# Re-ordered image end with contiguous read slots, and a second norm taken from centred output weights

### Which function is being tuned?

```
h = concat([patches(x) @ W.T + b + pos, txt])         # 36 image + 32 text tokens, width 256
y = layernorm(h)
q, k, v = split(y @ Wqkv.T); q, k = l2norm(q), l2norm(k)        # 16 heads of 16
a, b = sigmoid(y @ Wg.T + bg), sigmoid(y @ Wb.T + bb)
S = a (S - b (S k) k^T) + b v k^T ;  o = S q           # one step per token, in order
h = h + o @ Wout.T
z = layernorm(h)
comb = softmax(z @ router) at its two largest of 8, renormalised
h = h + sum_e comb_e * (silu(z @ w1_e) @ w2_e)
      + sigmoid(z @ gate_w) * ((silu(z @ g) * (z @ u)) @ shared_down)
```

### Which lines change?

Read slots that VectorE reduces are laid out with the summed index innermost; those that TensorE sums keep their order. GpSimd waits only for the state of its chunk before it writes them. 14 of the warming matmuls ahead of the second image sum go, those ahead of the turn go from 14 to 8, and a few are added at the start. The output weights are loaded as before and replaced on ScalarE by (mean of the row) minus (weight), the means being kept; the attention product then gives the negative of the centred update, which is subtracted from the first norm's centred h (`attended`), and the means come from four products side by side with it (`attended_means`), added back for the residual. The image parts sit earlier among the text chunks, the first output-weighting part of VectorE one gap group earlier (`WEIGHTS_AT`), and the fourth text chunk's keys come from PSUM.

```diff
-CELL_FROM = {(0, 0): 0, (0, 1): 0, (0, 2): 0, (1, 0): 0, (1, 1): 1}
-CELLS_AT = {(0, 2): (0, 1), (0, 5): (0, 2), (0, 8): (1, 0), (1, 3): (1, 1)}
+CELLS_AT = {(0, 2): (0, 1), (0, 5): (0, 2), (0, 8): (1, 0), (1, 2): (1, 1)}
-WARM = 9
-WARM_SUMS, WARM_OUT, WARM_TURN, WARM_NORM = 14, 14, 3, 5
+WARM_PIECE, WARM_MEAN = (9, 2, 3), 2
+WARM_OUT, WARM_TURN, WARM_NORM = 8, 3, 5
-PREPARE_PLAN = (1, 3, 3, 2, 2, 2, 1, 1, 2)
-ACT_PLAN = (1, 1, 1, 3, 4, 2, 1, 1)
-POOL_PLAN = (2, 3, 1, 0, 0, 1, 0, 0)
+PREPARE_PLAN = (1, 3, 3, 2, 2, 2, 1, 0, 3)
+ACT_PLAN = (0, 1, 3, 4, 2, 1, 1, 0)
+POOL_PLAN = (5, 1, 0, 0, 0, 1, 0, 0)
-WEIGHTS_AT = ((6, 3), (6, 4), (7, 0))
+WEIGHTS_AT = ((6, 0), (6, 3), (6, 4))
...
+        def read_slots(i, c):
+            flat = read[:, c].rearrange("p x r k -> p (x r k)")
+            if c < SUM_END[i]:
+                return flat.rearrange("p (x r k) -> p r k x", r=ROWS, k=C)
+            return flat.rearrange("p (r k x) -> p r k x", r=ROWS, k=C)
...
+            def attended_means(i):
+                matmuls(bank[4][:, 0:TOK[i]],
+                        [(mean_w[:], h[i][:, d, :]) for d in range(KD)]
+                        + [(wo_mean[:, n:n + 1].to_broadcast([P, P]), o_heads[i][:, n]) for n in range(TURNS)], pe_mean)
...
             output_sums(0, 0)
             pe.wait_ge(k_in, LANES_DONE[1])
-            warm(WARM_SUMS)
             output_sums(0, 1)
             warm(WARM_OUT)
             heads_turned(0)
             warm(WARM_TURN)
             attention_out(0)
-            warm(WARM_NORM)
-            means(1, 0)
+            attended_means(0)
             warm(WARM_NORM)
             variances(1, 0)
...
             attention_out(1)
+            attended_means(1)
             for n in range(DOWN_BEFORE + 1, E):
                 down(n)
-            means(1, 1)
             down(E)
...
+            def output_weight_means():
+                act.wait_ge(ld_out, 16)
+                for n in range(TURNS):
+                    act.activation(sq[n][:].rearrange("p k t -> p (k t)")[:, 0:D], wo[:, n], ACT.Copy, scale=1.0 / D,
+                                   accum_out=wo_mean[:, n:n + 1]).then_inc(act_wmean, 1)
+            def output_weights_centred():
+                for n in range(TURNS):
+                    act.wait_ge(act_wmean, TURNS)
+                    act.activation(wo[:, n], wo[:, n], ACT.Identity, scale=-1.0, bias=wo_mean[:, n:n + 1])\
+                       .then_inc(act_centred, 1)
...
+                if c == SUMS[0][0][1]:
+                    output_weight_means()
+                    output_weights_centred()
...
-            todo = [lambda: heads_turned(0), lambda: squares(1, 0), lambda: deviations(0), lambda: hidden(0), lambda: hidden(1),
+            heads_turned(0)
+            todo = [lambda: deviations(0), lambda: hidden(0), lambda: hidden(1),
...
+                if c == 1:
+                    squares(1, 0)
...
-                    if g < sum(CHUNKS) - 1:
-                        pool.wait_ge(dve_prod, g)
-                    else:
-                        pool.wait_ge(dve_S, g + 1)
+                    pool.wait_ge(dve_S, g + 1)
...
-                        if first and g < sum(CHUNKS) - 1:
-                            pool.wait_ge(dve_terms, g + 1)
...
+            def attended(i):
+                dve.wait_ge(pe_wout, i + 1)
+                dve.tensor_tensor(xc[i][:], xc[i][:], blocks(7, i), ALU.subtract).then_inc(dve_xc, 1)
             def residual(i):
-                dve.wait_ge(pe_wout, i + 1)
-                dve.tensor_tensor(h1[i][:], blocks(7, i), h[i][:], ALU.add).then_inc(dve_h1, 1)
+                t = TOK[i]
+                dve.wait_ge(pe_mean, norm_no(1, i) + 1)
+                dve.wait_ge(dve_xc, norm_no(1, i) + 1)
+                dve.tensor_tensor(h1[i][:], xc[i][:], bank[4][:, 0:t].unsqueeze(1).to_broadcast([P, KD, t]), ALU.add)\
+                   .then_inc(dve_h1, 1)
...
-            spread([lambda: outputs(0, 7), lambda: outputs(0, 8)], [(0, 8, 1), (1, 0, 0)])
-            parts = ([lambda: residual(0), lambda: centred(1, 0), lambda: variance(1, 0), lambda: normalised(0),
+            spread([lambda: outputs(0, 7), lambda: outputs(0, 8)], [(0, 8, 1), (0, 8, 2)])
+            parts = ([lambda: attended(0), lambda: residual(0), lambda: variance(1, 0), lambda: normalised(0),
                       *(lambda e=e: scaled(0, e) for e in range(EARLY[0]))] + routing(0))
-            spread(parts, [(1, 1, 2), (1, 1, 4), (1, 2, 1), (1, 2, 4), (1, 3, 0), (1, 3, 1)]
-                   + ([(1, 3, 2)] * 3 + [(1, 3, 3)] * 4 + sorted(free(1, 4) * 3))[:len(parts) - 6])
+            spread(parts, [(1, 0, 1), (1, 0, 3), (1, 0, 4), (1, 1, 1), (1, 1, 3), (1, 1, 4)]
+                   + ([(1, 2, 0)] * 3 + [(1, 2, 1)] * 4 + sorted(free(1, 2, range(2, 5)) * 2 + free(1, 3) * 3))[:len(parts) - 6])
```

More of the change, by code:

```diff
@@ L172, in fused_block @@
         wo = sb("wo", [P, TURNS, D])
+        wo_mean = sb("wo_mean", [P, TURNS])
         wr = sb("wr", [P, KD, E + 1])
@@ L315, in fused_block @@
         (act_sq, act_rstd, act_k, act_q, act_v, k_in, v_in, q_in, act_ksq, act_qsq, act_lane_rstd, act_guard, act_cells, act_root, act_tanh, act_gate, act_neg,
-         act_decay, act_sums, act_turned, act_t9, act_hs, act_h1) = (
+         act_decay, act_sums, act_turned, act_t9, act_hs, act_h1, act_wmean, act_centred) = (
             sem(n) for n in ("act_sq", "act_rstd", "act_k", "act_q", "act_v", "k_in", "v_in", "q_in", "act_ksq", "act_qsq", "act_lane_rstd",
                              "act_guard", "act_cells", "act_root", "act_tanh", "act_gate", "act_neg", "act_decay", "act_sums", "act_turned", "act_t9",
-                             "act_hs", "act_h1"))
+                             "act_hs", "act_h1", "act_wmean", "act_centred"))
         (pool_const, pool_rstd, pool_kkp, pool_qkp, pool_gam, pool_beta, pool_xv, pool_xk, pool_solve, pool_X,
@@ L424, in matmuls, with means @@
                     mm.then_inc(done, 1)
[L426 to L432, removed]
+            def means(i):
+                if i == 0:
                     pe.wait_ge(dve_h, 1)
@@ L435, in means @@
                     pe.wait_ge(ld_txt, 16)
-                matmuls(stats(phase, i)[:, 0:TOK[i]], [(mean_w[:], src[:, d, :]) for d in range(KD)], pe_mean)
+                matmuls(stats(0, i)[:, 0:TOK[i]], [(mean_w[:], h[i][:, d, :]) for d in range(KD)], pe_mean)
+            def attended_means(i):
+                matmuls(bank[4][:, 0:TOK[i]],
+                        [(mean_w[:], h[i][:, d, :]) for d in range(KD)]
+                        + [(wo_mean[:, n:n + 1].to_broadcast([P, P]), o_heads[i][:, n]) for n in range(TURNS)], pe_mean)
             def variances(phase, i):
@@ L576, in output_sums @@
                 elif i:
-                    pe.wait_ge(act_turned, i)
+                    pe.wait_ge(dve_h1, i)
                 matmuls(bank[4][:, 0:(b - a) * ROWS * C].rearrange("p (n x) -> p n x", n=b - a),
@@ L597, in attention_out @@
                 pe.wait_ge(act_turned, i + 1)
-                if i == 0:
-                    pe.wait_ge(ld_out, 16)
+                pe.wait_ge(act_centred, TURNS)
                 for blk in range(KD):
@@ L671, in last_up @@
                 if n < len(LAST_BANKS):
+                    if LAST_BANKS[n] == 4:
+                        pe.wait_ge(dve_h1, TILES)
                     if n == 0:
@@ L713, in _ @@
             pe.wait_ge(dve_const, 1)
-            warm(WARM)
             for n in range(PIECES):
+                warm(WARM_PIECE[n])
                 pe.wait_ge(ld_patch[n], 16)
@@ L724, in _ @@
                         mm.then_inc(pe_patch, 1)
-            means(0, 0)
-            means(0, 1)
+            warm(WARM_MEAN)
+            means(0)
+            means(1)
             pe.wait_ge(dve_xc, 1)
@@ L1120, in read_out @@
                     for first in (0, DH // 2):
-                        pool.memset(read[:, 0, first:first + DH // 2], 0.0).then_inc(pool_read, 1)
+                        pool.memset(read_slots(0, 0)[:, :, :, first:first + DH // 2], 0.0).then_inc(pool_read, 1)
                 else:
-                    if g < sum(CHUNKS) - 1:
-                        pool.wait_ge(dve_prod, g)
-                    else:
-                        pool.wait_ge(dve_S, g + 1)
+                    pool.wait_ge(dve_S, g + 1)
                     if c == GROUPS[i][grp][0] or g == 1:
@@ L1131, in read_out @@
                         dims = slice(first, first + half)
-                        if first and g < sum(CHUNKS) - 1:
-                            pool.wait_ge(dve_terms, g + 1)
[L1134 to L1138, removed]
+                        shape = [P, ROWS, C, half]
+                        pool.tensor_tensor(read_slots(i, c)[:, :, :, dims],
+                                           S[:, g, :, dims].unsqueeze(2).to_broadcast(shape),
+                                           qdec[i][:, c, dims].rearrange("p j k -> p k j").unsqueeze(1).to_broadcast(shape),
```

(33 more changed lines are left out.)

### What did one profiled run look like?

The page is one execution under the profiler, slowest core; times in us unless marked ns, Lnnn a source line. Parts: engine busy times, 40 slices in busy tenths (PEclk is TensorE's granted clock), DMA queues, the critical chain, the costliest instruction groups (busy, mean ns, idle before and its releaser), DMA issues.

```text
span 124.3 us, 3197 instructions; the slowest of 8 cores (121.4 to 124.3 us)
## 1 busy us (share of the span) xinstructions
PE 98.3 (79%) x1244; PEld 92.0 (74%) x1244; DVE 88.7 (71%) x217; ACT 36.4 (29%) x105; POOL 60.6 (49%) x124
## 2 busy tenths in 40 slices
PE   6968999985400059999999994999395999899991
PEld 6946889984300059999999994989294999799880
DVE  1005485699979999799988999999499722573351
ACT  4000562897531231141231165242000110442100
POOL 3000263499879999974986744350499201000000
PEclk9999999999995555899999999999999999999999
DMA  3994000000239999800000000017000001000001
GB/s 96 225 263 168 5 5 0 5 3 5 80 99 264 277 365 289 327 5 0 0 0 5 0 0 3 0 32 189 0 0 0 0 5 47 0 0 0 5 0 42
DMA packets 3578, 8.73 MB, mean 70 GB/s; under 512 B 620, under 2 KB 2540, under 8 KB 3308
## 3 DMA queue, kind: packets, MB, share of 16 engines
q1 hardware_dynamic: 2444, 7.17, 19.3%
q10 hardware_dynamic: 1120, 1.37, 3.9%
HBM read 8.25 MB, written 0.28 MB: 69 GB/s over the span
## 4 chain that ended last, share of the span: by engine, by line
PE 37%; DVE 15%; POOL 11%; DMA 7%; issue 5%; ACT 1%; POOLq 0%; ACTq 0%; DVEq 0%; SPq 0%
PE bank L422 25%; PE bank L711 6%; DMA wq_room<-comb_d 6%; POOL read L1134 5%; PE bank L663 4%; DVE terms L1401 3%; DVE S L1408 3%; DVE W L1389 2%; POOL read L1142 2%; POOL heads_room L1151 2%; DMA comb_d<-comb 1%; POOL X L369 1%; POOL pool_room L362 1%; PE bank L590 1%; DVE x L1235 1%
## 5 line engine op out<-in xcount | busy, mean ns | idle before, releaser
L422 PE MATMUL bank<-read,cst 128*128 128x128 f32 (+1 forms) x120 | 16.6, 307 | 12.2 <-POOL read L1142 12.2
L1134 POOL TENSOR_TENSOR read<-S,qdec 128x256 f32<-128x256 f32 x32 | 20.7, 657 | 11.2 <-DVE terms L1401 8.3
L422 PEld LDWEIGHTS bank<-read,cst 128*128 128x128 f32 x120 | 16.4, 223 | 12.3 <-issue 12.3
L711 PE MATMUL bank<-mean_w 128*128 128x128 f32 x100 | 14.3, 304 | 1.1 <-DVE mean_w L1199 1.1
L711 PEld LDWEIGHTS bank<-mean_w 128*128 128x128 f32 x100 | 13.5, 217 | 1.2 <-DVE mean_w L1199 1.1
L1031 POOL TENSOR_TENSOR rstd<-vare,minus_half 72x2 f32<-72x2 f32 (+1 forms) x4 | 2.5, 630 | 22.7 <-DVE vare L1229 22.7
L1408 DVE TENSOR_REDUCE S<-terms 128x128 f32<-128x640 f32 x16 | 13.0, 814 | 0.3
L422 PE MATMUL bank<-x,wu 128*128 128x144 f32 (+1 forms) x80 | 10.9, 287 | 2.1 <-ACT heads_room L945 1.6
L1389 DVE TENSOR_REDUCE W<-prod 128x32 f32<-128x544 f32 x16 | 11.4, 710 | 1.3 <-ACT prod L905 1.1
L422 PEld LDWEIGHTS bank<-x,wu 128*128 128x128 f32 x80 | 10.2, 190 | 2.8 <-ACT heads_room L945 1.9
L663 PE MATMUL bank<-heads_room,wd 128*128 128x144 f32 x64 | 9.2, 294 | 3.6 <-DVE heads_room L1503 2.1
(11 more groups left out here) (142 smaller groups left out, 186.9 us busy)
## 6 DMA issues: line engine op xcount, KB each, us to landing
wu<-w_up SPq DMA_DIRECT2D x1, 2048.0 KB, 11.2
wd<-w_down SPq DMA_DIRECT2D x1, 2048.0 KB, 18.1
wq_room<-comb_d SPq DMA_DIRECT2D x1, 648.0 KB, 7.0
patch_room<-w_patch ACTq DMA_DIRECT2D x2, 256.0 KB, 4.5
wsu<-w_shared_up SPq DMA_DIRECT2D x1, 512.0 KB, 12.0
patch_room<-patches SPq DMA_DIRECT2D x3, 144.0 KB, 5.6
wq_room<-w_qkvg ACTq DMA_DIRECT2D x1, 320.0 KB, 8.3
wq_room<-w_qkvg SPq DMA_DIRECT2D x1, 256.0 KB, 8.5
```

The lines of the kernel that those rows point to most:

```text
L422: mm = pe.matmul(dst, l, r, start=(n == 0), stop=(n == len(pairs) - 1))
L711: pe.matmul(bank[3][:, 0:P], mean_w[:], mean_w[:], start=True, stop=True)
L1134: pool.tensor_tensor(read[:, c, dims], S[:, g, :, dims].rearrange("p r j -> p j r").unsqueeze(3) .to_broadcast([P, half, ROWS, C]), qdec[i ...
```

### How long did it take before?

| | |
|---|---|
| median of 3 runs | 126.05 us (125.9 to 128.06) |
| profiled execution: time, span of its slowest core | 126.21 us, 124.3 us |
| spans of its cores | 121.4 to 124.3 us |
| busy: PE / DVE / ACT / POOL | 98.3 / 88.7 / 36.4 / 60.6 us |
| granted TensorE clock, 3.1 us slices | 0.9 to 37 us, 0.5 from 37 to 50 us, 0.8, then 0.9 to the end |
| L1355, output reduction of one chunk, 640 elements a lane, read at a stride, x6 | 1,261 ns mean |
| L1408, reduction to S, 640 elements a lane, read in order, x16 | 814 ns mean |
| L1134 and L1142, read-out products of GpSimd | 657 and 439 ns mean |

### What was predicted before the run?

TensorE is nearly gapless with the text's up and down products from about 102.5 us, so the gain is how much sooner they begin: 2.5 less 0.5, so 2 us, giving 124.0 us, range 122.3 to 125.8.

### What happened to the run time?

New time over old: 1.0217, so slower.

The changed kernel takes 128.93 us (median of 10 runs), the kernel before 126.08 us beside it: ratio 1.0217, 95% interval 1.0187 to 1.0247. It is slower by 2.8 us, outside the predicted range.

The account below looks back on a forecast made before the run.

Parts of the forecast that it names:

- the image's attention product: End of the image on TensorE: with fewer warming matmuls ahead of it, it comes about 4 us earlier.
- new ones for the image parts: VectorE's chain among the text chunks: new waits for the image parts, some 1 to 2 us.
- GpSimd's weighted values: Text's down products: the values TensorE waited 1.46 us for at 95.43 come about 2 us sooner.
- 0.81 us for a reduction: VectorE's output reductions: 0.4 us saved on each, if they take the 0.81 us of the S reduction.
- 1.3 us off the last three: VectorE's three output reductions at 93.22 shorten by 1.3 us.
- the 1.60 us wait for the routing weights: VectorE in the text strand: it loses its 1.60 us wait for the routing weights' load.
- 0.68 us for the product that had taken 1.65: VectorE's product at 71.29: loses most of the 1 us by which it exceeds its usual 0.69.
- The added means: TensorE ahead of the text's ups: the attended means cost 0.5 us more.
- the load of the routing weights: Between image and last products: unchanged at 7.01 us, landing near 85 us instead of 88.5.
- the routing weights 4.2 us sooner than before: End of the image strand: the routing weights leave about 3.5 us sooner, after VectorE's one or two waits.
- the text's up products begin 2.5 us sooner: Last products on TensorE: net gain 2.5 less 0.5, so 2 us.
- The strongest way to slower: Clock falls back: second image sum 7 instead of 4.6 us, end near 128.8; chance of over 2% slower 0.05.

### Why was the prediction wrong?

**The main cause.** The prediction was 124.0 us; the kernel took 128.93. GpSimd's read-out products were rewritten to walk rows, steps and dimensions, with the summed dimension innermost, so that VectorE could reduce contiguous slots. In that order a 256-element product takes at least 816 ns on the slowest core instead of 621, and a 128-element one 455 instead of 398, in every chunk. With the old loop order of the products put back (and that of two memsets, 0.25 us each) and everything else of the change kept, the kernel took 123.14 us, a ratio to before of 0.9734 (0.9668 to 0.98): the order costs 5.8 us. With only the products changed to another order that also keeps the four steps innermost, it took 123.89 us, 5.0 less than the changed kernel. With the new slots and order alone in the kernel before, it took 130.94 us, 4% slower. From both sides the cause is the same and larger than the loss.

**The step that failed.** The prediction put the image's attention product "about 4 us earlier", because the fillers (warming matmuls) ahead of the second sum go and those ahead of the turn shrink, and it took the products that both must wait for at their old lengths. It priced VectorE's new read of the slots, and put GpSimd's new write of them at nothing without a reason, though the diff rewrites both. With 816 ns products, TensorE waited 2.60 us for GpSimd just where the fillers had been, on the slowest core. On core 3, whose clock was full there in both kernels, the turn, which stands just ahead of the attention product, moved from 62.50 to 61.65 us, 0.85 us and not 4; in the changed kernel with the old order it moved to 59.39, 3.1 us.

**The same cause on VectorE, and the way to the end.** The prediction had VectorE's chain lose a few waits and gain 1 to 2 us of new ones for the image parts. It didn't foresee waits for GpSimd: 0.89 and 1.20 us ahead of the two last image reductions on the slowest core. The product of the second text chunk stood at 66.87 us instead of 63.01 on core 3; with the old order it was at 64.61, so 2.3 us of the delay are the order's; the other 1.6 us stay with the old order too, where the parts moved ahead of it are the same. Behind it the long products cost VectorE again: three short instructions of the routing took 0.56, 0.52 and 0.81 us, where they take 0.15, 0.17 and 0.52 with the old order, and each ended within 0.03 us of the GpSimd product that ran beside it. The rows show that they end together; what holds them they don't show. By the fifth text chunk the chain was 3.5 us later than with the old order. The prediction also had GpSimd's weighted values, for which TensorE waits ahead of its later down products, "about 2 us sooner". On core 3 TensorE went on with them at 94.79 us, 1.1 us later than before (93.67), and with the old order at 90.75, 2.9 us sooner. From there TensorE had no gap to the text's up products, which began at 102.36 us instead of 100.80, and at 98.32 with the old order. The span followed: 124.2 us changed, 122.6 before, 120.1 with the old order.

**What was right.** VectorE's own terms were: 0.81 us for a reduction (measured 0.809), 1.3 us off the last three (3.62 to 2.26), the 1.60 us wait for the routing weights gone, 0.68 us for the product that had taken 1.65. The added means put 0.4 us on TensorE's work ahead of the text's ups (0.5 forecast). One term was mis-sized without harm: the load of the routing weights, forecast unchanged at 7.01 us, took 3.8 us on the slowest core (3.7 to 5.6 over the cores, where the kernel before had 5.3 to 7.0), and TensorE and VectorE had no wait for it. Without the longer products the plan holds: in the changed kernel with the old order, core 3 has the routing weights 4.2 us sooner than before (3.5 forecast), the text's up products begin 2.5 us sooner (2 forecast), and the kernel takes 123.14 us. The forecast of 124.0 was in effect one of that kernel.

**The rival that came in part.** The strongest way to slower was a clock lost through fewer fillers, with a second sum of 7 us and a time near 128.8. That this time almost fits is luck; the reason fits only partly. On three of eight cores the granted clock read 0.72 over 56 to 62 us, the second sum took 6.30 us instead of 4.67 on a core at full clock, and those three were the longest of that run, 126.3 to 126.8 us against at most 125.2. So the lost clock explains about 1.6 us of the slowest core's time. But with the fillers put back, 14 ahead of the second sum and 14 instead of 8 ahead of the turn, the sum was 4.60 us on all cores and the kernel took 129.76 us, no better, as the fillers cost the time that the clock gave. And with the old loop order and still without those fillers, TensorE waited at most 1.14 us for the second sum, all eight cores had it in 4.68 us, and the kernel took 123.14. In the changed kernel the clock was lost on the three cores that had waited longest for GpSimd, 2.43 to 2.75 us; taken as the cause it would have led to the wrong repair. The wait alone doesn't decide it: with the queries stored in order, one core lost the clock after a wait of 2.00 us.

**Within the loop order.** Two things add up. With the queries stored so as to be read in order, the 256-element product took 707 ns; with the steps innermost, one operand repeated over them, 633 ns with the rows outermost and 621 with the dimensions outermost. A stride of four f32 elements in one operand thus cost 109 ns (103 to 127 core by core). The other 74 ns (71 to 85) came with a second moving operand and an innermost loop of eight elements instead of four, which no run parts. The Trainium skill (GPSIMD Engine Reference, Performance pitfalls for Q7 kernels) states that reading SBUF at an inner step of more than 8 bytes makes an element about 50% dearer. The trace agrees in direction but not in size: with the 16-byte step the whole instruction took 816 against 707 ns, 15% more.

### What carries over to other kernels?

When a layout is changed for its reader, price the writer too: count its instructions, and find a row of that engine with the same innermost strides before taking the old length over. Layout and loop order are separate choices; here the contiguous slots could be kept for VectorE and filled in the old order, and that was the difference between 2% slower and 2 to 3% faster. A longer instruction of one engine can also lengthen short ones of another that run beside it, as GpSimd's products did to VectorE's routing here, so its price isn't only where someone waits for its result. And when fillers are taken away on TensorE, look at what stands behind them: they may have hidden a wait for an engine that the same change makes slower.

### What did the runs show of the hardware?

GpSimd's product of 256 elements depends on how its operands move in the innermost loop (617 to 636 ns at the shortest, over cores and two orders, with one operand repeated over an innermost loop of four and the other in order; 707 to 719 ns with both moving in order over eight; 816 to 844 ns with one of those at a stride of four elements) and not visibly on where its result goes: with the same operands, results written in order or at a stride of 20 elements (old order), and in order or at a stride of 32 (new order), took alike. Its memsets of the first slot do depend on that: 301 to 318 ns written in order, 527 to 598 at a stride of 32 elements.

VectorE's reduction of 640 elements to 32 took 1,232 to 1,299 ns with the summed index at a stride of 32 elements and 797 to 823 ns with it contiguous.

In the changed kernel the image's middle up products met the lower clock too, after TensorE had idled 3.4 us for ScalarE instead of 1.6: 24 records took 6.06 us on core 6 instead of 3.21. Core 5 idled the same 3.4 us and kept its full clock (1.00 over 78 to 82 us, where core 0 had 0.50). Yet its down products began no sooner than core 0's (89.95 against 89.89 us), since they waited for VectorE's terms. A halved clock off the critical chain cost nothing there.
